# A 0/1 matrix marked from adj by a threshold, adj_t compared below the diagonal, z columns in groups of 7, 7 and 2, and a two-term y

**Profile.** One profiled execution on the slowest core, in us unless ns is written; L12 is line 12 of the kernel. 1 busy time (PEld: TensorE's weight loads), 2 busy tenths in 40 slices (PEclk: granted clock), 3 DMA queues, 4 the chain that ended last, 5 costly groups with the idle time before them and its releaser, 6 DMA issues.

```text
span 298.4 us, 3032 instructions; the slowest of 8 cores (288.8 to 298.4 us)
## 1 busy us (share of the span) xinstructions
PE 238.1 (80%) x1093; PEld 192.1 (64%) x1093; DVE 194.3 (65%) x311; ACT 134.8 (45%) x181; POOL 73.1 (24%) x66
## 2 busy tenths in 40 slices
PE   0756689956759998799969796996999999983960
PEld 0644567735538786588847574884888887873940
DVE  1597823777893699999997969581157753417252
ACT  0488893765545968638587321412022500300110
POOL 6031200666430222022235992043000000000000
PEclk9979699996777999799997979997999997998695
DMA  6999959997569089775252800318000000000002
GB/s 149 325 339 315 290 175 331 358 354 289 205 256 381 5 271 308 254 294 206 110 144 81 273 2 11 130 38 349 2 0 2 0 0 3 0 0 0 2 5 75
DMA packets 14246, 47.24 MB, mean 158 GB/s; under 512 B 1424, under 2 KB 5520, under 8 KB 9872
## 3 DMA queue, kind: packets, MB, share of 16 engines
q1 hardware_dynamic: 13776, 44.35, 43.8%
q0 software_dynamic: 448, 2.62, 2.3%
HBM read 46.44 MB, written 0.52 MB: 157 GB/s over the span
## 4 chain that ended last, share of the span: by engine, by line
PE 37%; DVE 27%; issue 11%; DMA 10%; POOL 9%; ACT 4%; SPq 0%; DVEq 0%; POOLq 0%; ACTq 0%
PE acc L1319 10%; PE acc L1265 8%; DVE t_stage L869 8%; DMA t_stage<-adj_t 7%; PE acc L1345 6%; POOL w_prod L518 4%; POOL dinv_s L511 4%; DVE t_stage L865 3%; DMA e_rows<-adj,e_get 3%; PE acc L1403 3%; DVE v_lo L771 3%; PE acc L1310 2%; PE acc L1371 2%; DVE top_idx L781 2%; DVE top_val L778 1%
## 5 line engine op out<-in xcount | busy, mean ns | idle before, releaser
L1265 PE MATMUL acc<-v_hi,now_hi 128*128 128x512 f32 x128 | 59.6, 466 | 29.4 <-DVE v_lo L771 29.4
L1265 PE MATMUL acc<-v_lo,now_hi 128*128 128x512 f32 x128 | 58.1, 454 | 0.0
L1265 PEld LDWEIGHTS acc<-v_hi,now_hi 128*128 128x128 f32 x128 | 29.3, 229 | 40.2 <-issue 33.5
L511 POOL TENSOR_TENSOR dinv_s<-deg,halves 128x1 f32<-128x1 f32 x16 | 24.2, 1515 | 110.1 <-DVE deg L880 110.1
L869 DVE SCALAR_TENSOR_TENSOR t_stage<-a_stage,t_stage 128x2048 f32<-128x2048 f32 x14 | 32.0, 2287 | 12.0 <-DMA t_stage<-adj_t 11.9
L865 DVE SCALAR_TENSOR_TENSOR t_stage<-t_stage,rs,rs_row 128x1024 f32<-128x1024 f32 x32 | 39.6, 1278 | 0.0
L1265 PE MATMUL acc<-v_hi,kept 128*128 128x512 f32 x96 | 37.7, 393 | 0.6 <-ACT held L605 0.3
L1265 PE MATMUL acc<-v_lo,kept 128*128 128x512 f32 x96 | 37.5, 390 | 0.0
L1265 PEld LDWEIGHTS acc<-v_lo,now_hi 128*128 128x128 f32 x128 | 29.3, 229 | 6.6
L577 ACT CAST now_hi<-t_stage 128x1024 fp32r<-128x1024 f32 x16 | 16.8, 1051 | 35.0 <-DVE t_stage L865 28.4
L1319 PE MATMUL acc<-z_hi,c_hi 128*128 128x512 f32 x64 | 25.9, 405 | 0.2 <-issue 0.2
(11 more groups left out here) (225 smaller groups left out, 428.9 us busy)
## 6 DMA issues: line engine op xcount, KB each, us to landing
t_stage<-adj_t SPq DMA_DIRECT2D x16, 1024.0 KB, 8.8
a_stage<-adj SPq DMA_DIRECT2D x14, 1024.0 KB, 6.1
x_tile<-x SPq DMA_DIRECT2D x16, 256.0 KB, 9.2
own_rows<-adj SPq DMA_DIRECT2D x2, 1024.0 KB, 9.9
own_cols<-adj_t SPq DMA_DIRECT2D x2, 1024.0 KB, 6.2
w_early<-w_seq SPq DMA_DIRECT2D x1, 1024.0 KB, 13.8
w_raw<-w_seq SPq DMA_DIRECT2D x1, 1024.0 KB, 7.7
wo_raw<-w_out SPq DMA_DIRECT2D x1, 1024.0 KB, 5.5
```

The source lines that it names most:

```text
L511: nc.gpsimd.tensor_tensor(dinv_s[:, one], deg[:, one], halves[:, 0:1], ALU.pow).then_inc(scale_ready, 1)
L1265: mm = nc.tensor.matmul(acc[:, j, :], rows[:, j * P:(j + 1) * P], v[:, k, :], start=(first and n == 0), stop=(last and n == 1))
```

**Starting point.**

| | before |
|---|---|
| time, median (3 runs) | 299.72 us (299.54 to 302.07) |
| profiled execution | 300.14 us, span of the slowest core 298.4 us |
| spans of the cores | 288.8 to 298.4 us, mean granted clock 0.901 to 0.928 |
| busy | PE 238.1 (80%), DVE 194.3 (65%), ACT 134.8 (45%), POOL 73.1 (24%) |
| DMA | 47.24 MB |

**Task.**

```python
# layer 0: adj is (2048, 2048), symmetric, 0/1 edges and ones on the diagonal, scaled by d_i * d_j
A = (adj + adj.T) * 0.5 + eye
dinv = sum(A, axis=1) ** -0.5
y = adj @ (dinv[:, None] * A * dinv[None, :])
y = y @ x
x = layernorm(x + y)
# layer 1: graph attention, 16 heads of 32; the mask is -65500 * (1 - adj)
seq = (x @ W_seq).reshape(N, 16, 32)
scores = leaky_relu(seq @ a1 [:, None] + seq @ a2 [None, :], 0.2) + (1 - adj) * -65500
hidden = softmax(scores) @ seq          # by head
out = layernorm(x + elu(hidden @ W_out + b_out))
```

**Patch.**

- The stream: VectorE marks adj > split_at (0 or 1) straight from the loaded rows, for both groups of columns and for the 256 own columns (c_own), which are kept for all 16 row blocks. The diagonal gets its term as before. The matmul no longer waits for adj_t.
- The degree comes from a row sum of adj alone, on ScalarE. Rows of adj_t are loaded only up to the diagonal block, compared with adj for equality, and the same tile then takes adj divided by d_i * d_j, for the check.
- The 16 column blocks of z are two groups of 7, and the 2 own ones, which are multiplied from c_own at the end. W_seq by a1 and a2, before on GpSimd and VectorE, is 16 small matmuls with a transposed copy of W_seq (w_t, a new input).
- z is scaled by root as well, so that y is the 0/1 marks by z_hi and z_lo in two terms, and each y block is scaled when x is added. There is no c_lo, and no load of own columns. The fetched rows are marked in the same way (split_extra, c_ext).
- The list of further nodes is made within the stream and just behind it, and its rows are fetched ahead of the flag. w_raw is loaded after the own columns of z, no longer after the last bank of the stream.

```diff
-
-        parts = [(0, range(0, GB)), (1, range(0, HB)), (0, range(GB, HB + GB)), (1, range(HB, NB))]
-        last_rows = range(HB + GB, NB)
+        groups = (range(OB, OB + GW), range(OB + GW, NB))
+        parts = [(0, range(0, 4)), (1, range(0, 8)), (0, range(4, 12)), (1, range(8, 16)), (0, range(12, 16))]
         units = [(half, k, i) for i, (half, ks) in enumerate(parts) for k in ks]
 
         def used_now(k):
 
-            return k // GB % 2
+            return k // 4 % 2
...
+        z_order = [*groups[1], *groups[0], *range(OB)]
+        sum_order = [4, 5, 0, 1, 2, 3, 6]
...
         @block.sync
         def _(sp):
 
+            def load_a(k):
+                if place(k) >= RING:
+                    if k in (PICK_AT + RING - OB, PICK_AT + RING - OB + 1):
+                        sp.wait_ge(mask_ready, k - (PICK_AT + RING - OB) + 1)
+                    else:
+                        sp.wait_ge(scaled, k - RING + 1 if k < PICK_AT else k - OB + 1 if k < PICK_AT + OB else k - RING + 1)
+                sp.dma_start(a_of(k)[:], adj_b[k]).then_inc(a_in[place(k) % RING], 16)
+
+            def load_x(k):
+                if k >= XR:
+                    sp.wait_ge(v_ready, k - XR + 1)
+                sp.dma_start(x_tile[k % XR][:], x_b[k]).then_inc(x_in[k % XR], 16)
+
+            def load_t(k):
+                if k >= 2:
+                    sp.wait_ge(checked, k - 1)
+                sp.dma_start(t_ring[k % 2][:, 0:(k + 1) * P], adj_tb[k][:, 0:(k + 1) * P]).then_inc(t_in[k % 2], 16)
+
+            def load_own(b):
+                sp.wait_ge(scaled, PICK_AT + b - RING + 1)
+                sp.dma_start(a_ring[(PICK_AT + b) % RING][:], adj_b[b]).then_inc(a_in[(PICK_AT + b) % RING], 16)
+
...
-            for k in range(NB):
-                s = k % 3
-                if k >= 3:
-                    sp.wait_ge(summed, k - 1 if k >= 4 else 1)
-                sp.dma_start(rows_of(k)[:], adj_b[k]).then_inc(rows_in[s], 16)
-                if k >= 3:
-                    sp.wait_ge(checked, k - 2)
-                sp.dma_start(t_stage[s][:], adj_tb[k]).then_inc(rows_in[s], 16)
-                if k >= 4:
-                    sp.wait_ge(v_ready, k - 3)
-                sp.dma_start(x_tile[k % 4][:], x_b[k]).then_inc(x_in[k % 4], 16)
...
-            sp.wait_ge(summed, NB)
-            sp.dma_start(own_cols[0][:], cols_b[0]).then_inc(cols_in[0], 16)
-            sp.wait_ge(checked, NB)
-            sp.dma_start(own_cols[1][:], cols_b[1]).then_inc(cols_in[1], 16)
-            sp.wait_ge(bank_done, HB * len(parts))
-            sp.dma_start(w_raw[:], w_v).then_inc(wx_in, 16)
+            for k in range(PICK_AT):
+                load_a(k)
+                load_x(k)
+                if k >= 2:
+                    load_t(k - 2)
+                if k == 4:
...
+                if k == 5:
+                    sp.dma_start(wt_early[:], wt_v).then_inc(wt_in, 16)
+            load_t(PICK_AT - 2)
+            for b in range(OB):
+                load_own(b)
+            load_t(PICK_AT - 1)
+            for k in range(PICK_AT, NB):
+                load_a(k)
+                load_x(k)
+                if k > PICK_AT:
+                    load_t(k - 1)
+            load_t(NB - 1)
...
             for b in range(OB):
                 sp.dma_start(x_t[b][:], x_b[b]).then_inc(xo_in, 16)
-            sp.wait_ge(col_done, HB)
+            sp.wait_ge(col_done, OB)
+            sp.dma_start(w_raw[:], w_v).then_inc(wx_in, 16)
             sp.dma_start(wo_raw[:], wo_v).then_inc(wo_in, 16)
 
...
                 nc.gpsimd.tensor_tensor(dinv_s[:, one], deg[:, one], halves[:, 0:1], ALU.pow).then_inc(scale_ready, 1)
-                for n in range(2 * (k - WA_AT), 2 * (k - WA_AT) + 2) if WA_AT <= k < WA_AT + CT else ():
...
-            for i in range(POOLED):
-                j = z_order[i]
-                pool.wait_ge(zhi_ready, i + 1)
-                nc.gpsimd.tensor_tensor(z_lo[j][:], held[j][:], z_hi[j][:].bitcast(F32), ALU.subtract).then_inc(zlo_ready, 1)
...
+            pool.wait_ge(list_ready, 1)
+            pool.wait_ge(checked, NB)
+            for e in range(EB):
+                fetch(e_rows[e][:], adj, e_get[:, e:e + 1], e_in[e])
+            pool.wait_ge(v_ready, NB)
+            for e in range(EB):
+                fetch(x_t[OB + e][:], x, e_get[:, e:e + 1], xe_in)
...
 
         @block.scalar
         def _(act):
-            def lead_now(k):
-
-                act.wait_ge(scaled, 2 * k + 1)
-                if k >= 2:
-                    unit_read(act, used_now(k - 2), k - 2)
-                nc.scalar.copy(now_hi[k % 2][:], t_stage[k % 3][:, half_cols(used_now(k))]).then_inc(now_ready, 1)
-
-            def lead_kept(k):
-                act.wait_ge(scaled, 2 * k + 2)
-                if k >= KEPT:
-                    unit_read(act, 1 - used_now(k - KEPT), k - KEPT)
-                nc.scalar.copy(kept[:, k % KEPT, :], t_stage[k % 3][:, half_cols(1 - used_now(k))]).then_inc(kept_ready, 1)
+            def row_sum(k):
+                wait_a(act, place(k))
+                nc.scalar.activation(unread[:], a_of(k)[:], ACT.Copy, accum_out=row_sums[:, k:k + 1]).then_inc(summed, 1)
+
...
             def check(k):
 
-                t = t_stage[k % 3][:, k * P:N]
-                act.wait_ge(now_ready, k + 1)
-                act.wait_ge(kept_ready, k + 1)
+                t = t_ring[k % 2][:, 0:(k + 1) * P]
+                act.wait_ge(scaled, k + 1)
                 nc.scalar.activation(t, t, ACT.Square, scale=2.0, bias=minus_one[:]).then_inc(squared, 1)
                 act.wait_ge(squared, k + 1)
...
+            def lead_z(n):
+
+                j = z_order[n]
+                act.wait_ge(zscale_ready, 1)
+                if j < OB:
+                    act.wait_ge(col_done, j + 1)
+                    act.wait_ge(z_ready, GW)
+                    src = acc[:, 4 + j, :]
+                elif j in groups[1]:
+                    act.wait_ge(b_summed, n + 1)
+                    act.wait_ge(scaled, NB if j == NB - 1 else NB - 1)
+                    src = held[j][:]
+                else:
+                    act.wait_ge(a_summed, sum_order.index(j - OB) + 1)
+                    act.wait_ge(bank_done, GW * len(parts))
+                    src = held[j][:]
+                nc.scalar.activation(z_hi[j][:], src, ACT.Copy, scale=z_scale[:, j:j + 1]).then_inc(zhi_ready, 1)
+
+
+            act.wait_ge(consts, 6)
...
-                if k == NB - 1:
-                    for j in range(NB - 2, NB):
-                        scale_held(j)
-                    act.wait_ge(cols_in[0], 16)
-                    act.wait_ge(checked, NB - 1)
-                    nc.scalar.copy(c_hi[0][:], own_cols[0][:]).then_inc(chi_ready, 1)
-                check(k)
-                if k == GB - 1:
+                if k == 4:
                     hold(0)
-                if k == HB - 1:
+                if k == PICK_AT - 1:
+                    check(k - 2)
                     hold(1)
-                    act.wait_ge(norm_turned, 1)
-                    nc.scalar.copy(norm_sq[:, H:2 * H], norm_bank).then_inc(norm_sum, 1)
-                    act.wait_ge(held_ready, 2 * HB)
-                if HB <= k < NB - 1:
-                    for j in range(2 * (k - HB), 2 * (k - HB) + 2):
-                        scale_held(j)
-            act.wait_ge(checked, NB)
-            for i in range(NB):
-                lead_z(i)
+                    check(k - 1)
+                    check(k)
+            check(NB - 3)
+            check(NB - 2)
+            for n in range(4):
+                lead_z(n)
+            check(NB - 1)
+            for n in range(4, NB):
...
-                for i in range(EB):
-                    lead_t(near, i)
-                    lead_extra(i, 0)
-                    lead_row(i)
-                    lead_extra(i, 1)
+                def keep_extra(n):
+                    e, half = divmod(n, 2)
+                    act.wait_ge(near.e_turned, n + 1)
+                    nc.scalar.copy(c_ext[:, half * HB:(half + 1) * HB, e * P:(e + 1) * P], ps_e).then_inc(near.e_kept, 1)
+
+                keep_extra(0)
+                lead_t(near, 0)
+                keep_extra(1)
+                lead_row(0)
+                keep_extra(2)
+                lead_t(near, 1)
+                keep_extra(3)
+                lead_row(1)
...
+            def degree(k):
+                one = slice(k, k + 1)
+                dve.wait_ge(summed, k + 1)
+                nc.vector.tensor_scalar(deg[:, one], row_sums[:, one], rs_sq[:, one], rs_sq[:, one], ALU.mult, ALU.add).then_inc(deg_ready, 1)
+
+            def mark_edges(k):
+
+                a, now = a_of(k), used_now(k)
+                wait_a(dve, place(k))
+                if k >= 2:
+                    unit_read(dve, used_now(k - 2), k - 2)
+                nc.vector.tensor_scalar(now_hi[k % 2][:], a[:, group_cols(now)], split_at[:], None, ALU.is_gt).then_inc(now_ready, 1)
```

(233 more changed lines are left out.)

629 lines of the change are left out of this document (323 added, 306 removed).

**After the run.** The kernel now needs 1.1% more time.

The changed kernel takes 303.91 us (median), the kernel before 300.24 us in the same series: ratio 1.0113, 95% interval 1.0085 to 1.0142. It is about 1% slower, where 28 us less had been forecast. Medians are of all executions and ratios of the fast ones alone, as in some executions the cores of one die show a lower granted clock and a longer span. Four points in time say in which stage; "before" is core 6, "after" core 4, each the slowest of its profiled execution.

The account below looks back on a forecast made before the run. It took the stream forming z (until 163 us) and the y stage (until 255 us) to matter, the last 43 us unchanged. Gains 8 + 5 + 15 + 15 - 12, less 3, gave 28 us: 272 us, range 257 to 288.

Parts of the forecast that it names:

- VectorE finishes marking at about 130 us and the main groups end near 155 us, 8 us earlier: In the stream that forms z: marking of adj done at about 130 us, main-group matmuls done near 155 us, 8 us gained.
- 1.3 us twice for the comparison: In the stream on VectorE: comparing with adj_t costs about 1.3 us twice per block on average, more for the last blocks.
- 1.8 us for the marks of a block: In the stream on VectorE: marking one block takes an estimated 1.8 us, from 0.55 us per 512-wide tensor_scalar.
- The queued matmuls that were to cover the picking of neighbours: Mid-stream: picking neighbours is one 24 us piece on VectorE, covered by matmuls already queued on TensorE.
- Half of adj_t is not loaded: In the stream: half of the adj_t load goes; no gain of its own was given for it.
- Own columns: After the main groups: 64 matmuls take 15 us, 5 us of gaps go, y starts at about 172 us instead of 185.
- The y stage: The stage behind the stream: starts at about 172 us and ends at about 227 us instead of 255.3.
- 15 us for 64 matmuls less: In the y stage: 64 of 192 matmuls go, at 0.23 us each, a gain of 15 us.
- 15 us for the fetch of rows: In the y stage: the 8.41 us row fetch and the splitting ahead of it are no longer waited for, gaining 15 us.
- 12 us back for the late weights: In the y stage: w_raw loads only after the own columns, first features wait until about 190 us, losing some 12 us.
- 3 us for shorter products: In the y stage: shorter products cover the layer norm less well, a loss of 3 us.
- The other side: VectorE falls behind in stream and split of z, w_raw late: y ends 4 us later, 304 us; chance of slower 0.04.

**Why the prediction was wrong.**

The forecast was 272 us, 28 us less than before; the changed kernel takes 303.91 us, 1.1% more. Gains of the runs told here are over the changed kernel, by each run's ratio to the kernel before in its own series, as the series differ by up to 3 us.

**The main cause.** The stream of adj, in which z is formed, ends at 187.8 us instead of 163.2, and this 24.6 us takes back all that the later stages win. Two things make it late. First, the comparison of adj with adj_t on VectorE, with its scaling, the check on ScalarE and the load of adj_t: with all of these cut to 128 columns in every block, the kernel took 277.12 us, 29 us less. Second, the place of one small operation on VectorE, which does its work strictly in program order: with the rest part of v (the second of the two terms in which v goes to TensorE) made before the marks of the next block, not behind them, and all work kept, it took 295.73 us, 9.6 us less. Both together gave 264.07 us. The change took adj_t away from the operand of the matmuls, but it left the comparison in the queue of the engine that makes the operands.

**The step that failed: "VectorE finishes marking at about 130 us and the main groups end near 155 us, 8 us earlier".** VectorE finished marking at 159 us, and the main groups ended at 187.8. The durations behind this step were right: 1.3 us twice for the comparison was forecast (1.28 and 1.35 us measured), 1.8 us for the marks of a block (0.68, 0.68 and 0.35 us measured). What failed is the overlap: they were added up as if VectorE could run ahead of TensorE, and as if nothing were left on VectorE between the last marks and the end of the stream.

- The tiles of marks that are used at once have two buffers. The marks of block 6 wait for TensorE's unit of block 4 (14 matmuls), which itself stands behind four units of older blocks: VectorE idles for 11.8 us there, and for 34.8 us in all before the marks. Before the change ScalarE, not VectorE, wrote these buffers and did this waiting (6.6 us), while VectorE went on.
- The rest part of v of block 5 stands behind the marks of block 6 in VectorE's program. TensorE needs it for its next unit and idles 2.7 us; such waits come seven times, 19.2 us in all. With the rest part moved ahead of the marks they fell to 8.1 us. (Before the change TensorE waited for the rest part too, 29.4 us in all, behind late rows, VectorE's sums and GpSimd's products; what is new is 23 us of waits for the marks and for the held sums of a group.)
- The queued matmuls that were to cover the picking of neighbours did not suffice. The marks of block 9 start at 79.9 us and those of block 10, with the picking and the comparisons of blocks 8 and 9 between, at 115.25 us. TensorE runs out of work and idles for 6.7 us before the marks of block 10 come. With the comparison cut to 128 columns this wait was 1.1 us: the picking alone was nearly covered, the comparisons with it were not.
- The part below the diagonal grows with the block: the two operations of the comparison take 0.7 us each in block 3 and 2.3 us each in block 15. So VectorE is relieved early, where it idles anyway, and not late. Behind the last marks the comparisons of blocks 14 and 15 precede the one-hot tiles, the list and the last unit of the stream. With the comparison cut in these two alone, the kernel took 296.54 us, 8.7 us less.

**"Half of adj_t is not loaded".** 39.33 MB are moved instead of 47.24. It did not help, since the queue of loads became bound by waits: for the last blocks the row load stands behind a load of adj_t that waits for the check of an earlier block, 12.6 us a block. With the row loads ahead of the waiting ones and the check before the row sum, the kernel took 300.22 us, 4.4 us less. This was not in the forecast; it is real and small.

**Own columns: right.** 15 us were forecast for the 64 matmuls, and they take 14.7 us with no gap, against 21.7 us with gaps for the last 64 before.

**The y stage: near in size, by terms that cancel.** It was to shrink from 70 to 55 us and takes 58.0. The sum had 15 us for 64 matmuls less, 15 us for the fetch of rows, with the splitting ahead of it, that is no longer waited for, 12 us back for the late weights and 3 us for shorter products.

- The matmuls are right: TensorE is busy for 53.0 us of the stage instead of 66.9, 13.9 us less.
- The fetch had nearly nothing to give. It stood on the chain of waits before, but TensorE was busy meanwhile: it idled for 3.5 us in the whole stage, 0.2 us of it for the fetched rows. Now it idles for 5.0 us.
- The late weights cost well under what was put on them: with the weights loaded earlier the kernel took 302.29 us, 4.5 us less, not 12. The forecast took the delay of the first features for lost time, but TensorE's own products stand ahead of them. They begin 20.5 us behind the first product (18 was forecast), and with the early load still 15.8 us behind it, with no wait of TensorE in between.

The two errors have opposite signs, so that the stage came out 3 us from the forecast is luck.

**The other side** of the prediction had VectorE falling behind in the stream and in the split of z, the weights late too, and 304 us; slower had 4 in 100. The time and the stream are as it said. The split of z is not: the y products follow the own columns with no wait for z. Its 304 us was a total without terms, so that it hits the time is in part luck. That VectorE would fall behind could be read in the diff: two buffers, and one engine that both waits for TensorE and feeds it.

**What is left open.** Of the comparison's 29 us, the last two blocks are 8.7 and the order of the loads and the check 4.4 (these were measured singly, and they may overlap). The rest, some 16 us, would by the traces lie from block 8 on, as nothing is gained up to the marks of block 9; how it divides between VectorE's time, ScalarE's check and the loads was not tried. With the three changes of order and place together, all work kept, the kernel took 284.17 us, 5.5% less than before the change (ratio 0.9446). So about 20 us of the 32 us between forecast and measured time were order and place alone. The other 12 us, from 272 to 284, no run divides further.

**What to carry to other kernels.**

Before adding up durations of an engine, ask at each operation that waits for a buffer what stands behind it in the same program: if the consumer that frees the buffer needs one of those, the two engines take turns, and the sum of durations says nothing. Work taken out of an operand's path but left in the queue of the engine that makes the operands is still on the path; here it cost 29 us with its check and its load, in a kernel of 304. A saving that grows towards the start of a stream (a triangle) is worth little if the engine idles there and is full at the end. And a transfer on the chain of waits is worth only the idle time that it causes: the 8.4 us fetch of rows, with 15 us forecast for taking it off the chain, had made TensorE wait 0.2 us.

**What the runs showed of the hardware.**

The same kind of mask, 128 x 1792, f32 to bf16, took 2.16 us on VectorE before the change and 1.15 us after. Before, GpSimd was busy for 7.5 of the 8 us around it (164 to 172 us) with subtractions; after, it is idle during both operations. The Trainium skill, page SBUF — State Buffer, section "SBUF: two separate sides", says that VectorE in its two-port modes and GpSimd take one shared pair of ports as an exclusive lock for a whole instruction; the two durations agree with that, but no run here changed GpSimd alone.

In the changed kernel a tensor_scalar on f32 takes 0.35 us for 256 columns and 0.68 us for 896, which is 0.52 ns for a further column; the scalar_tensor_tensor of the comparison takes 1.21 us for 1024 columns and 2.28 us for 2048, which is 1.05 ns. The Trainium skill, page VectorE: DVE Perf Modes, section "The perf-mode tier table", has tensor_scalar on f32 in SBUF at twice the rate of tensor_tensor; the trace agrees, for this operation on two tensors, and it is why the marks are cheap.

The turns between the two engines can cost more than the idle time. Busy time by stage of the changed kernel, with the granted clock of TensorE as the third number from the end:

```profile
21.00:43.70 22.70, 17.00 (x42) 12.88 (x43) 8.07 (x23) 10.96 (x19) 1.98 (x3) 0.65 0.65 197
43.70:56.50 12.80, 12.80 (x57) 10.54 (x57) 4.08 (x9) 7.89 (x13) 1.77 (x3) 1.00 0.70 226
```

In the first stretch each unit begins after 2.7 us and more of idle time, the clock is 0.65 of full speed on average, which is mostly the 1.2 GHz level, and 14 matmuls take 5.1 to 6.0 us; in the second there is no wait, the clock is 1.00, the 2.4 GHz level, and 57 matmuls take 12.8 us, 0.22 each. An idle time of 2.7 us does not always have this effect. All four of these units began after it:

```profile
29.98 5.06 PE acc L1459 x14
...
62.64 3.45 PE acc L1459 x14
...
68.81 3.44 PE acc L1459 x14
...
74.96 4.85 PE acc L1459 x14
```

The second and third came after TensorE had worked without a break from 37.8 to 59.9 us, and kept the full clock. With the rest part of v made first, the clock from 10 to 35 us is 0.93, against 0.80 in the changed kernel. Over the whole stream TensorE is idle for 51.8 us where it was 37.1, and busy for 136.0 us where it was 126.1, at a mean clock of 0.85 instead of 0.90; a part of the busy time is small matmuls that the change brought into the stream.
